# Second-pass attention logits over the head's own band of rows

## The diff under test

The second-pass logits take their keys and their queries from the head's own band, with the two rows of maxima: 50 rows at row 0 or 64 in the causal attention, 26 rows at row 0, 32, 64 or 96 in the last. Columns, order, banks and waits are the same. The first attention already had its own path (`near_logits`).

```diff
                     for kt, q0, q1, at in segs:
-                        mm = pe.matmul(dst[:, at:at + q1 - q0], keys_of(r, True, slot, c, slice(kt * P, (kt + 1) * P)),
-                                       B.Q[a.key_rows(r, True), slot, c, base + q0:base + q1], start=at == 0, stop=True, skip_group_check=True)
+                        mm = pe.matmul(dst[:, at:at + q1 - q0], B.K[a.own_rows(r, True), slot, c, r, kt * P:(kt + 1) * P],
+                                       B.Q[a.own_rows(r, True), slot, c, base + q0:base + q1], start=at == 0, stop=True, skip_group_check=True)
                     mm.then_inc(e["logits"].sem, 1)
```

## The computation

```python
# second block: B, S, H = 2, 1024 tokens here, 16 heads of width 8
scores = jnp.einsum('bhqd,bhkd->bhqk', q, k) * scale
scores = jnp.where(causal[None, None], -jnp.inf, scores)
attn = jax.nn.softmax(scores, axis=-1)
out = jnp.einsum('bhqk,bhkd->bhqd', attn, v)
...
# fourth block: 16 heads, two softmaxes of width 4 for each
def sdpa(qi, ki):
    s = jnp.einsum('bnhd,bmhd->bhnm', qi, ki) * scale
    p = jax.nn.softmax(s, axis=-1)
    return jnp.einsum('bhnm,bmhe->bhne', p, v)
a1 = sdpa(q[:, :, :, 0], k[:, :, :, 0])
a2 = sdpa(q[:, :, :, 1], k[:, :, :, 1])
o = a1 - lam * a2
```

## Where the time went without the edit

| | |
|---|---|
| profiled execution | 1237.23 us |
| span of its slowest core | 1235.5 us |
| TensorE matmul busy over the span | 955.2 us (77%) |
| VectorE, ScalarE busy over the span | 754.9 us (61%), 577.4 us (47%) |
| causal attention, 760 to 800 us: TensorE, VectorE, ScalarE busy of 40 us | 37.74, 29.36, 27.65 |
| last attention, 1130 to 1160 us: TensorE, VectorE, ScalarE busy of 30 us | 27.46, 23.96, 19.95 |
| granted clock in those two stretches | 1.00, 1.00 |

### Its profile

How to read it: one execution, slowest core, us unless ns; L and a number is a source line. 1 busy time by engine, 2 the same in 40 slices (tenths; PEclk the granted TensorE clock), 3 DMA queues, 4 the chain that set the end, 5 groups by cost and what they waited for, 6 DMA issues and landing times.

```text
span 1235.5 us, 23206 instructions; the slowest of 8 cores (1225.1 to 1235.5 us)
## 1 busy us (share of the span) xinstructions
PE 955.2 (77%) x9198; PEld 509.5 (41%) x9198; DVE 754.9 (61%) x1509; ACT 577.4 (47%) x1384; POOL 243.4 (20%) x258
## 2 busy tenths in 40 slices
PE   5669989689689978978965779987953375779986
PEld 2335543363453336345323432322443361652333
DVE  2843507768764776775545657766689944457731
ACT  3324554575654558556444026666410014335775
POOL 3020325407200450630040012233000013000010
PEclk9777999899899989979986769999865667887998
DMA  4873302504500260350401601000000013300000
GB/s 112 237 188 65 70 18 65 137 2 102 125 2 0 70 157 2 81 120 2 166 0 34 147 1 27 2 12 6 1 2 1 1 28 126 92 24 2 18 7 7
DMA packets 39740, 69.83 MB, mean 57 GB/s; under 512 B 11215, under 2 KB 14904, under 8 KB 38864
## 3 DMA queue, kind: packets, MB, share of 16 engines
q1 hardware_dynamic: 38608, 68.12, 22.0%
q10 hardware_dynamic: 1024, 0.23, 0.1%
HBM read 31.54 MB, written 11.72 MB: 35 GB/s over the span
## 4 chain that ended last, share of the span: by engine, by line
PE 54%; DVE 23%; ACT 9%; issue 5%; POOL 2%; DMA 2%; SPq 1%; ACTq 1%; PEld 0%; PEldq 0%; DVEq 0%
PE psum L963 5%; PE psum L926 4%; DVE arena L2004 4%; DVE m_part L1857 3%; DVE arena L1986 3%; PE psum L893 3%; PE psum L765 3%; PE psum L782 2%; PE psum L798 2%; PE psum L1100 2%; ACT arena L1502 2%; PE psum L1116 2%; PE psum L1118 2%; PE psum L1087 2%; PE psum L999 2%
## 5 line engine op out<-in xcount | busy, mean ns | idle before, releaser
L1502 ACT ACTIVATE arena<-psum 128x512 f32<-128x512 f32 (+1 forms) x352 | 185.7, 584 | 118.9 <-PE psum L926 68.3
L1857 DVE TENSOR_REDUCE m_part<-psum 128x2 f32<-128x1024 f32 (+1 forms) x128 | 147.1, 1184 | 48.9 <-PE psum L893 35.2
L2446 POOL TENSOR_TENSOR arena<-arena 128x512 f32<-128x512 f32 x64 | 107.8, 1699 | 235.4 <-DVE arena L2004 234.9
L926 PE MATMUL psum<-arena 128*128 128x256 bf16 (+2 forms) x448 | 96.2, 311 | 16.6 <-ACT arena L1502 6.0
L1421 ACT ACTIVATE arena<-psum,arena 128x128 f32<-128x128 f32 x256 | 92.9, 492 | 27.0 <-DVE arena L1810 27.0
L2004 DVE SCALAR_TENSOR_TENSOR arena<-psum,arena 128x512 f32<-128x512 f32 x128 | 87.0, 744 | 15.5 <-ACT arena L1586 12.7
L963 PE MATMUL psum<-arena 128*32 128x256 f32 (+3 forms) x896 | 76.1, 445 | 9.5 <-POOL arena L2421 4.6
L1421 ACT ACTIVATION_READ_ACCUMULATOR arena<-psum,arena 128x1 f32 x256 | 75.1, 333 | 0.0
L2421 POOL TENSOR_SCALAR_AFFINE_SELECT arena<-arena 128x128 f32<-128x128 f32 x128 | 36.5, 310 | 173.1 <-ACT arena L1502 173.0
L893 PE MATMUL psum<-arena 24*128 24x512 bf16 (+4 forms) x320 | 59.5, 388 | 13.1 <-DVE m_part L1857 5.5
L926 PEld LDWEIGHTS psum<-arena 128*128 128x128 bf16 x448 | 33.1, 99 | 86.4 <-ACT arena L1502 46.6
(11 more groups left out here) (287 smaller groups left out, 1859.6 us busy)
## 6 DMA issues: line engine op xcount, KB each, us to landing
arena<-arena SPq DMA_DIRECT2D x132, 128.0 KB, 2.4
arena<-parts SPq DMA_DIRECT2D x48, 192.0 KB, 7.1
arena<-arena SPq DMA_DIRECT2D x28, 256.0 KB, 3.4
arena<-in_f_w SPq DMA_DIRECT2D x2, 2048.0 KB
parts<-arena SPq DMA_DIRECT2D x5, 576.0 KB, 4.7
arena<-in_f_tab SPq DMA_DIRECT2D x1, 2048.0 KB
parts<-arena SPq DMA_DIRECT2D x10, 192.0 KB, 3.7
parts<-arena SPq DMA_DIRECT2D x5, 384.0 KB, 4.8
```

The source lines that it names most:

```text
L926: mm = pe.matmul(dst[:, at:at + q1 - q0], keys_of(r, True, slot, c, slice(kt * P, (kt + 1) * P)), B.Q[a.key_rows(r, True), slot, c, base + ...
L1502: act.activation(B.PT[:, n % 8, 0:cols], bank[a.logit_banks[n % len(a.logit_banks)]][:, 0:cols], ACT.Exp, scale=a.scale) \
L1857: dve.tensor_reduce(row[:, h0:h1 + 1:h1 - h0], score_ring[r % 2].rearrange("p (r x) -> p r x", r=2)[:, :, 0:x1 - x0], AX_X, ALU.max).then_ ...
L2446: pool.tensor_tensor(by_cos[:, i % 2, half], by_cos[:, i % 2, half], by_sin[:, i % 2, half], op).then_inc(e["sum"].sem, 1)
```

## Timing with the edit

Change in run time: +4.0%.

The changed kernel takes 1290.51 us (median), against 1238.57 us before: a ratio of 1.040, 95% interval 1.038 to 1.042. The profiled span is 1283.6 us in place of 1235.5 us.

What follows compares the result with a forecast made beforehand. The prediction took TensorE, almost without a gap, to bound the causal and last attentions. Overlap would save about 10 us and 8 us there, other stages unchanged: 1238.6 - 18 = 1220 us, range 1206 to 1236.

Steps and rivals of the forecast that it cites:

- Where TensorE is the limit: Causal attention (736 to 872 us) and last attention (1132 to 1216 us): TensorE runs almost without a gap in both.
- Matmuls of disjoint bands in different banks run side by side: Neighbouring heads' logits were to overlap like the first-pass pair, which hands over after 0.32 us against 0.54 us at full height.
- What the overlap is worth: Last attention: up to 0.44 us a quad, some 12 us, taken as 8 us; causal: 0.25 us a quad, about 10 us.
- counts of 28 and 38 quads: Quads of four heads over which the overlap's saving was counted: 28 in the last attention, 38 in the causal one.
- The sum "1238.6 - 18 = 1220": Whole kernel: the old time less 18 us of overlap in the two attentions, remaining stages unchanged, gives 1220 us.
- The rival that was named: Banded logits don't overlap and each pays a 0.1 us handover: 29 us, hence 1268 us; slower by over 2% given 0.04.

## Review

### Why the prediction was wrong

The prediction was 1220 us, 1.5% faster, from overlap; measured were 1290.51 us, 4.0% slower. The main cause: with logits that read 26 or 50 rows in place of 128, TensorE is no longer granted its full clock in the last attention and in the last part of the causal one, and everything on that engine, the untouched weighted sums included, then runs at 1.2 GHz instead of 2.4 GHz. In the last attention the granted clock went from a mean of 0.90 to 0.50 and the stretch from 105.5 to 136.0 us; in the causal one from 0.98 to 0.84, and from 125.5 to 135.7 us (one core, whose span grew by 40.1 us in all).

**Where TensorE is the limit: right.** It is the limit in both stretches (busy for 90% of each before), which is why a slower clock there counts in full. ScalarE's idle time for the logits of the last attention rose to 56.9 us, from 14.2 us in a window that held 112 of its 128 exponentials.

**Matmuls of disjoint bands in different banks run side by side: right.** In the causal attention after, two logits of 512 columns took 0.39 us in all and handed over to the first pass after 0.23 us; before it was 0.61 and 0.54 us. First before, then after:

```profile
777.23 0.61 PE L926 MATMUL psum<-arena 128*128 128x512 bf16 x2
777.77 0.39 PE L893 MATMUL psum<-arena 48*128 48x512 bf16 x2
```

```profile
749.16 0.39 PE L926 MATMUL psum<-arena 50*128 50x512 bf16 x2
749.39 0.38 PE L893 MATMUL psum<-arena 48*128 48x512 bf16 x2
```

The Trainium skill (TensorE: Matmul & The Clock Gate, Part 3, "The mechanism") says the same of matmuls placed in different row groups; the trace agrees.

**What the overlap is worth: mis-sized, even at full clock.** The prediction took 8 us in the last attention, or 0.29 us for each of 28 quads (a quad is the work on four heads, from one weighted sum to the next). Where banded logits ran at full clock for a while, four quads took 12.01 us in place of 12.68 us, a gain of 0.17 us each, as ScalarE's exponentials come next (waits of 0.46 and 0.47 us). In the causal attention the gain was real while the clock held, but small: a hundred exponentials in 78.6 us against 81.5 us, so 2.9 us for 25 quads or 0.12 us each, where 0.25 us was forecast. The prediction's counts of 28 and 38 quads also leave out the first few of the 32 and 40.

**The sum "1238.6 - 18 = 1220" takes nothing from the old time but the overlap: this is the step that failed.** Every duration read from the two stretches was one at full clock, and the sum took that clock as given. On core 5 the span grew by 40.1 us, where the sum had only the 18 us saved. Three measurements show that the rows took it away:

- With all second-pass logits reading 66 rows, in the old order and with nothing overlapping, the last attention ran at a clock of 0.50 to 0.51 for 149.6 to 151.2 us, with TensorE busy for 97% of it. The kernel before, busy for 90%, ran at 0.90. The kernel took 1.053 times as long as before. The rows left out had multiplied zeros.
- With only the last attention's logits put back to 128 rows, that stretch was back at 0.90 to 0.92 and 103.7 to 105.6 us, and the whole at 1.008 times the kernel before.
- With full-height logits in the first of the last attention's four items and banded ones after it, the clock rose to 1.00 in that item and was at 0.50 within 17 us of the first banded matmul (1153 to 1170 us), to the end; on another core within 4 us.

The Trainium skill (TensorE: Matmul & The Clock Gate, Part 1, "What's actually happening") says that the gate is set by how busy TensorE has recently been. Read as busy time, the measurement decides against it: 97% busy and half the clock.

**The rival that was named also missed.** It let bands not overlap and charged each logits a handover of 0.1 us, for 1268 us. Bands do overlap. The kernel did end slower, but by a mechanism that the prediction didn't list.

**Idle time as the cause was the strongest other explanation.** With every head reading the same 26 rows, so that heads can't run side by side, TensorE was busy for 95% of the last attention and still at 0.50 (138.4 us). Nor does the fall need a wait: in the run with a full-height first item seven cores had a wait of 1.66 us of TensorE for VectorE just ahead of it, but on the eighth TensorE had waited no longer than 0.37 us at a time. What stays open is where the limit lies. Nothing between 66 and 128 rows was run, and in the causal attention 50-row logits, beside a 48-row first pass and full-height mask matmuls, left the clock at 1.00 for 80 us on core 5 before it fell; which of the matmuls around them held it up was not taken apart.

### What to carry to other kernels

Rows that multiply by zeros look free, but here they paid for the clock: before a matmul's contraction is cut well below 128 rows (26 to 66 here) in a stretch that TensorE limits, reckon with the whole stretch at 1.2 GHz, untouched matmuls included. Overlap of row bands is worth its price only where it saves more than the clock costs, and the next engine's pace caps what it can save (some 0.17 us a quad at full clock, against 0.97 us lost in the quad that is shown). After any change to matmul shapes compare the granted clock, stretch by stretch, before reading anything else.

### What the runs showed of the hardware

- The granted clock isn't a matter of busy time alone. At 66 of 128 rows in the logits, TensorE was 97% busy for 150 us and stayed at 0.50.
- Near the limit the clock is not reproducible: with one more full-height matmul before every second logits, five cores ran the last attention in 129 us and two in 163 us, in one execution of one program.
- Even at the low clock overlap helps: the last attention took 150 to 151 us with 66 rows, where nothing overlapped, 138 us with every head in the same 26 rows, and 136 us with each head in its own.
- A granted clock of 0.81 over a stretch of the causal attention, neither of the two levels, appeared on some cores of most of the runs that took the change apart: with banding in the causal attention alone, on four of the eight, for some 80 us. The Trainium skill (TensorE: Matmul & The Clock Gate, Part 1, "Seeing it yourself") names a limit of 13/16 of the clock once three cores of a die run dense matmuls; 13/16 is 0.81, and a window of core 4 in that run agrees:

```profile
780.00:800.00 20.00, 19.08 (x140) 5.49 (x138) 15.37 (x15) 14.33 (x30) 4.33 (x16) 0.81 0.24 41
```
